# A graph network kernel: expert layer as one block, records moved between stages, queries spread earlier, semaphores cleared one stage later

## The diff under test

- The semaphores of a stage are cleared by POOL in the instruction stream behind the stage's block, with no block (and so no barrier) of its own, and their numbers come free one block later. The semaphores of POOL's DMAs come in two sets used in turn.
- `QueryRows` takes the spreading of the queries over the edges out of `edge_softmax`. It runs in the stage before (`mix0`'s first stage, and between lookup groups of `project_rows`) and leaves `S.q_row`.
- `RECS_AT` goes from (0, 60, 120, 144) to (30, 73, 116, 132): 30 record chunks are scattered in the last seven tiles of the first projection, 43, 43 and 16 in the softmaxes, and 284 in the expert layer. The records of the softmaxes are loaded one stage ahead.
- The expert layer is one block. Its weights load from the start of it; each expert's rows are turned before the second product of the expert before; the output bias moves from a matmul to the DVE that copies the output. POOL scatters 30 chunks at first, 218 beside the experts, and 36 behind the gather of the expert rows.
- `project_rows` uses three single PSUM banks for its rows in place of two pairs.

```diff
-RECS_AT = (0, 60, 120, 144)
+RECS_AT = (30, 73, 116, 132)
...
-        with nc.Block() as block:
-            @block.gpsimd
-            def _(pool):
-                if a.pool_dmas:
-
-                    pool.dma_reset()
-                for s in a.sems:
-                    pool.sem_clear(s)
+        if a.pool_dmas:
+            nc.gpsimd.dma_reset()
+            S.cleared.turn = 1 - S.cleared.turn
+        for s in a.sems:
+            nc.gpsimd.sem_clear(s)
+        S.cleared.later(a.held)
...
+class QueryRows:
...
+    def vector(self, dve, n):
...
+        if n == 0:
+            self.st = Steps(dve, self.step)
+            dve.wait_ge(self.landed, 16)
+            for x in range(H2):
+                dve.tensor_tensor_scan(flat(every[:, x]), flat(S.inside[:]),
+                                       self.rows[:, :, :, x].rearrange("c k j -> c (k j)"), 0.0, ALU.mult,
+                                       ALU.add).then_inc(self.filled, 1)
...
+        if n == 2:
+            dve.wait_ge(self.back, 1)
+            st(dve.tensor_copy(self.carried, self.back_ps))
+            for x in range(H2):
+                for k in range(KB):
+                    dve.scalar_tensor_tensor(every[:, x, k, :], S.first_run[:, k, :], self.carried[:, k, x:x + 1],
+                                             every[:, x, k, :], ALU.mult, ALU.add).then_inc(self.spread, 1)
...
@@ edge_softmax
-                dve.wait_ge(q_landed, 16)
-                for x in range(H2):
-                    dve.tensor_tensor_scan(flat(q_all[:, x]), flat(S.inside[:]),
-                                           q_rows[:, :, :, x].rearrange("c k j -> c (k j)"), 0.0, ALU.mult,
-                                           ALU.add).then_inc(q_filled, 1)
...
-                for x in range(H2):
-                    last = dve.tensor_tensor(qr[:, x], S.first_run[:],
-                                             carried_q[:, :, x].unsqueeze(2).broadcast_to([CK, KB, P]), ALU.mult)
-                st(last)
-                st(dve.tensor_tensor(q_all[:], q_all[:], qr, ALU.add))
...
-                st(dve.tensor_tensor(rowed[:], rows_ps[0:CK], q_all[:, 0:H], ALU.add))
+                st(dve.tensor_tensor(rowed[:], rows_ps[0:CK], S.q_row[:, 0:H], ALU.add))
...
@@ mix0, first stage, DVE
+                    query.vector(dve, 0)
                     dve.wait_ge(squared, NT)
...
+                    query.vector(dve, 1)
                     dve.wait_ge(logs, 2)
...
+                    for n in range(2, 5):
+                        query.vector(dve, n)
...
@@ gnn_first, POOL
+                    behind, each = NT - 7, -(-RECS_AT[0] // 6)
...
+                        if t == behind:
+                            pool.wait_ge(buckets.ready, 1)
+                        if t >= behind:
+                            first = (t - behind) * each
+                            records(pool, range(first, min(first + each, RECS_AT[0])))
...
@@ moe, POOL
+                pool.wait_ge(late_landed, 32)
+                records(pool, range(ROUTING_RECS))
+                pool.wait_ge(rows_ready, 1)
+                pool.wait_ge(zeroed, 16 * ZEROS)
+                for t in range(NT):
+                    pool.indirect_dma_start(buf, bass.IndirectOffsetOnAxis(ap=row_in[:, t:t + 1], axis=0), xl[:, t, :],
+                                            None, bounds_check=EX * SLOTS - 1, oob_is_err=False).then_inc(sent, 16)
+                middle = LATE - ROUTING_RECS - LAST_RECS
+                for e in range(EX):
+                    records(pool, range(ROUTING_RECS + e * middle // EX, ROUTING_RECS + (e + 1) * middle // EX))
+                    pool.wait_ge(out_copied, e + 1)
+                    pool.dma_start(ybuf[e * SLOTS:(e + 1) * SLOTS, :].rearrange("(r p) d -> p r d", p=P),
+                                   out[e % 2][:]).then_inc(stored[e % 2], 16)
...
+                for t in range(NT):
+                    pool.indirect_dma_start(y[:, t, :], None, ybuf, bass.IndirectOffsetOnAxis(ap=row_out[:, t:t + 1], axis=0)
+                                            ).then_inc(landed[t // PART], 16)
+                records(pool, range(LATE - LAST_RECS, LATE))
+                records.finish(pool)
...
@@ moe, PE
-                                pe.matmul(out_ps[:, r, 0:D], S.ones[0:1, :], b2s[s][:], start=False, stop=True
-                                          ).then_inc(out_mm[s], 1)
...
+                turn(0)
+                for e in range(EX):
+                    hide(e)
+                    if e + 1 < EX:
+                        turn(e + 1)
+                    put_out(e)
```

More of the change, by code:

```diff
@@ L124, in __call__, with __init__, block, later @@
         self.eng.wait_ge(self.sem, self.base + self.n)
+class Cleared:
+    def __init__(self):
+        self.waiting, self.blocks, self.turn = [], 0, 0
+        self.sets = []
+    def block(self, nc):
+        self.blocks += 1
+        return nc.Block()
+    def later(self, held):
+        self.waiting.append((self.blocks, held))
+    def free(self):
+        ready = [held for at, held in self.waiting if at < self.blocks]
+        self.waiting = [(at, held) for at, held in self.waiting if at >= self.blocks]
+        for held in ready:
+            held.close()
 class Alloc:
-    def __init__(self, nc, ctx, tag=""):
-        self.nc, self.ctx, self.tag, self.sems = nc, ctx, tag, []
+    def __init__(self, nc, ctx, cleared, tag=""):
+        self.nc, self.ctx, self.cleared, self.tag, self.sems, self.held = nc, ctx, cleared, tag, [], ExitStack()
         self.pool_dmas = False
@@ L188, in constants @@
     S.zeros = g.sb("zeros", [P, P + 1])
-    S.pool_dma = [g.sem(f"pool_dma{n}") for n in range(8)]
-    with stage(nc, "co_") as a, nc.Block() as block:
+    with stage(nc, S, "co_") as a, S.cleared.block(nc) as block:
         iota_i = a.sb("iota_i", [P, P], I32)
@@ L247, in edges @@
     S.carry_b = g.sb("carry_b", [HEADS, CH])
-    with stage(nc, "ed_") as a:
+    with stage(nc, S, "ed_") as a:
         pad_i = a.sb("pad_i", [1, 128], I32)
@@ L270, in edges @@
         ZW = zeros.shape[1]
-        with nc.Block() as block:
+        with S.cleared.block(nc) as block:
             @block.scalar
@@ L728, in __call__, with __init__, load, tensor @@
             pool.wait_ge(self.q_placed, 16 * len(self.tiles))
-def edge_softmax(nc, S, tag, q_at, H, weights=None, records=None):
+class QueryRows:
+    def __init__(self, S, a, H, q_at, room=None):
+        self.S, self.H, self.q_at = S, H, q_at
+        H2 = 2 * H
+        if room is None:
+            rows, every = a.sb("qr_rows", [CK, max(KB * P * H2, 3 * CH + KB * H2 + KB * P)]), a.sb("qr_all", [CK, KB * P * H2])
+            room = rows, every, rows
+        rows, every, room = room
+        self.rows = rows[:, 0:KB * P * H2].rearrange("c (k j h) -> c k j h", k=KB, j=P)
+        self.all = every[:, 0:KB * P * H2].rearrange("c (h k j) -> c h k j", h=H2, k=KB)
+        at = 0
+        self.end, self.run, self.into = (room[0:2 * HEADS, at + n * CH:at + (n + 1) * CH] for n in range(3))
+        at += 3 * CH
+        self.carried = room[:, at:at + KB * H2].rearrange("c (k h) -> c k h", k=KB)
+        at += KB * H2
+        self.other = room[:, at:at + KB * P].rearrange("c (k j) -> c k j", k=KB)
+        self.ps = a.ps("qr_ps", [P, 512])
+        self.back_ps = self.ps[0:CK, CH:CH + KB * H2].rearrange("c (k h) -> c k h", k=KB)
+        self.landed, self.filled, self.turned, self.linked, self.back, self.spread, self.step = (
+            a.sem("qr_" + n) for n in ("landed", "filled", "turned", "linked", "back", "spread", "step"))
+    def load(self, sp):
+        sp.dma_start(self.rows, self.q_at.rearrange("(k c j) h -> c k j h", k=KB, c=CK)).then_inc(self.landed, 16)
+    def vector(self, dve, n):
+        S, H, H2 = self.S, self.H, 2 * self.H
+        every = self.all
+        flat = lambda x: x.rearrange("c k j -> c (k j)")
+        fl4 = lambda m: m.rearrange("c h k j -> c h (k j)")
+        over = lambda m: flat(m).unsqueeze(1).broadcast_to([CK, H, KB * P])
+        if n == 0:
[5 more added lines that the diff above has]
+                                       ALU.add).then_inc(self.filled, 1)
+        st = self.st
+        if n == 1:
+            dve.wait_ge(self.turned, 1)
+            st(dve.tensor_copy(self.end[0:H2, :], self.ps[0:H2, 0:CH]))
+            st(dve.tensor_tensor_scan(self.run[0:H2, :], S.passes[0:H2, :], self.end[0:H2, :], 0.0, ALU.mult, ALU.add))
+            st(dve.memset(self.into[0:H2, :], 0.0))
+            dve.tensor_tensor(self.into[0:H2, 1:CH], self.run[0:H2, 0:CH - 1], S.linked[0:H2, 1:CH],
+                              ALU.mult).then_inc(self.linked, 1)
+        if n == 2:
[5 more added lines that the diff above has]
+                                             every[:, x, k, :], ALU.mult, ALU.add).then_inc(self.spread, 1)
+        if n == 3:
+            st(dve.tensor_scalar(self.other, S.type1[:], -1.0, 1.0, ALU.mult, ALU.add))
+            dve.wait_ge(self.spread, H2 * KB)
```

(113 more changed lines are left out.)

607 lines of the change are left out of this document (270 added, 337 removed).

## The computation

```python
# three graph attentions of layer 0 (4 heads, 4 heads, 1 head)
alpha = leaky_relu(out_i @ Q + out_j @ K, 0.2)     # per edge: the query of dst and the key of src
alpha = segment_softmax(alpha, dst, n)
...
# experts of layer 0: E = 8, C = 489 slots each, D = 256, F = 1024
logits = x @ gate_w + gate_b
idx = argmax(softmax(logits)); prb = the probability of idx
pos = position of the row within its expert; kept = pos < C
buf = zeros(E, C, D).at[idx, pos].set(x, mode='drop')
hmid = relu(einsum('ecd,edf->ecf', buf, w1) + b1)
ybuf = einsum('ecf,efd->ecd', hmid, w2) + b2
x = x + nan_to_num(ybuf[idx, min(pos, C - 1)] * (prb * kept))
...
# layer 1: a sum over edges whose rows are picked by src, so the edges are first sorted by src tile
output = segment_sum(adj_val * support[edge_col], edge_row)
```

## Where the time went without the edit

| stretch, us | what runs | POOL busy | DVE busy | PE busy |
|---|---|---|---|---|
| 190-440 | rows and queries of the first attention | 30.76 | 122.00 | 238.66 |
| 1010-1141 | first softmax, 60 record chunks | 88.00 | 96.44 | 26.59 |
| 1729-2041 | projection and 240 key chunks | 229.49 | 144.88 | 238.24 |
| 2041-2170 | second softmax, 60 record chunks | 88.41 | 96.44 | 15.97 |
| 2973-3029 | third softmax, 24 record chunks | 27.93 | 37.67 | 8.17 |
| 3614-3718 | routing, 40 record chunks | 69.91 | 18.52 | 31.17 |
| 3718-4037 | experts, 232 record chunks | 234.52 | 18.94 | 261.77 |
| 4037-4126 | gather and addition | 32.70 | 64.60 | 0.00 |

### Its profile

One profiled execution on the slowest core, in us unless ns is written; L12 is line 12 of the kernel. 1 busy time (PEld: TensorE's weight loads), 2 busy tenths in 40 slices (PEclk: granted clock), 3 DMA queues, 4 the chain that ended last, 5 costly groups with the idle time before them and its releaser, 6 DMA issues. The chain is left out here.

```text
span 5049.5 us, 70658 instructions
## 1 busy us (share of the span) xinstructions
PE 3411.2 (68%) x19402; PEld 2793.9 (55%) x19402; DVE 2672.6 (53%) x6370; ACT 1451.6 (29%) x3132; POOL 3038.4 (60%) x3068
## 2 busy tenths in 40 slices
PE   3896566627878697168886844444549718999879
PEld 2664455516777554067776743333425415777658
DVE  7462477677666164676663553333400065666567
ACT  0112233204444210034443002222201113666523
POOL 0014677667777577767775757777367722777720
PEclk9898799859999698589996765555569859999979
DMA  3122000016777443167775314222132122333310
GB/s 117 33 68 50 3 10 10 10 49 197 211 211 211 108 102 76 24 187 211 211 212 104 108 59 106 53 52 54 49 90 89 47 73 76 105 105 105 105 43 26
DMA packets 293747, 475.29 MB, mean 94 GB/s; under 512 B 125056, under 2 KB 174283, under 8 KB 292727
## 3 DMA queue, kind: packets, MB, share of 16 engines
q0 software_dynamic: 151008, 319.22, 23.8%
q1 hardware_dynamic: 126246, 132.76, 8.9%
q10 hardware_dynamic: 16130, 19.20, 1.2%
HBM read 406.90 MB, written 65.16 MB: 93 GB/s over the span
## 5 line engine op out<-in xcount | busy, mean ns | idle before, releaser
L1085 POOL DMA_INDIRECT a_x<-table,row_src x1248 | 1185.9, 950 | 435.7 <-issue 286.1
L1135 PE MATMUL a_sums<-a_mask,a_x 128*128 128x128 f32 x7488 | 1084.6, 301 | 512.7 <-issue 357.5
L1135 PEld LDWEIGHTS a_sums<-a_mask,a_x 128*128 128x128 f32 x7488 | 975.4, 209 | 622.3 <-issue 383.4
L721 POOL DMA_INDIRECT gn_ex<-k_tab,row_src x800 | 772.0, 965 | 304.4 <-issue 247.7
L1099 DVE SCALAR_TENSOR_TENSOR a_mask<-a_iota,rel,gn_ex 128x512 f32<-128x512 f32 (+1 forms) x1248 | 708.1, 609 | 1.2 <-issue 1.1
L1148 ACT COPY gn_h_t<-a_sums 128x508 f32 x832 | 485.9, 584 | 585.4 <-PE a_sums L1135 585.3
L986 POOL DMA_INDIRECT a_x<-support,la_s_row x464 | 443.4, 956 | 260.5 <-issue 139.5
L605 POOL DMA_INDIRECT s_rec<-mo_late_rec,mo_late_at x272 | 268.2, 986 | 156.6 <-issue 81.9
L1110 DVE TENSOR_TENSOR gn_h_t<-gn_h_t,a_sums 128x4 f32 x832 | 133.6, 161 | 356.9 <-ACT gn_h_t L1148 345.3
L1045 PE MATMUL a_sums<-a_x,a_mask 128*125 128x256 f32 x928 | 261.1, 408 | 56.0 <-DMA a_x<-support,la_s_row 50.4
L2195 PE MATMUL p_rows<-w_w,gn_h_t 128*125 128x512 f32 (+1 forms) x800 | 256.2, 486 | 43.0 <-PEq L156 43.0
(11 more groups left out here) (605 smaller groups left out, 6024.4 us busy)
## 6 DMA issues: line engine op xcount, KB each, us to landing
p_kl_lo<-lo_rows SPq DMA_DIRECT2D x112, 250.0 KB
a_x<-table,row_src POOLq DMA_INDIRECT x1248, 3.7
moe_w<-in_L_ffn_w SPq DMA_DIRECT2D x16, 1024.0 KB
gn_ex<-k_tab,row_src POOLq DMA_INDIRECT x800
table<-g1t_rows SPq DMA_DIRECT2D x50, 250.0 KB
table<-p_out ACTq DMA_DIRECT2D x50, 250.0 KB
a_x<-support,la_s_row POOLq DMA_INDIRECT x464, 2.8
h_old<-gn_h_t SPq DMA_DIRECT2D x1, 6250.0 KB, 20.4
```

Source lines behind the costliest of these rows:

```text
L721: pool.indirect_dma_start(S.k_edge[:, c, 0:self.H], None, self.k_tab, bass.IndirectOffsetOnAxis(ap=S.row_src[:, c:c + 1], axis=0)).then_in ...
L1085: pool.indirect_dma_start(x[v % BODY][:, u, :], None, table, bass.IndirectOffsetOnAxis(ap=S.row_src[:, c:c + 1], axis=0)).then_inc(landed[ ...
L1135: last = pe.matmul(sums[:, c % SUMS, h * P:(h + 1) * P], x[v % BODY][:, u, h * HID:(h + 1) * HID], mask[v % MASKS][:, u, h, :], start=True ...
```

## On the chip

Faster: a run takes 2.4% less time than it did.

The changed kernel took 4931.27 us (median of 4 runs, 4927.85 to 4939.97), the kernel before 5054.23 us beside it (5051.85 to 5062.2). The ratio is 0.9756, 95% interval 0.9742 to 0.977: 2.4% or 123 us faster, and 63 us slower than forecast. The profiled execution of the change took 4927.85 us.

What follows compares the result with a forecast made beforehand. POOL's indirect-DMA queue was taken to bound the four-head softmaxes and expert layer, DVE's chain the third softmax. Terms -96 - 17 - 46 - 35 + 10 = -184 us gave 4868 us, 8 times in 10 between 4805 and 4930.

Steps and rivals of the forecast that it cites:

- POOL's queue of record scatters sets a four-head softmax: Four-head softmaxes: POOL's indirect DMAs, 18 + 60 x 1.72 = 121 of 131 us, set the length; 131 to 83 us twice, -96.
- the prediction did name DVE's chain: Third softmax: DVE's chain of scans and waits sets it; without the query part 56 becomes 39 us, -17.
- the 96 + 17 = 113 us: Softmaxes: forecast savings of 96 us in the two four-head ones and 17 us in the third.
- the 82 us for POOL's queue: Four-head softmax after the change: with 43 chunks loaded ahead POOL needs about 43 x 1.72 + 8 = 82 us.
- some 75: Four-head softmax after the change: DVE needs some 75 us with its waits, less than POOL.
- Its own three terms for DVE (10, 9.6 and 20 us): Four-head softmax: DVE loses the query wait (10 us), eight scans (9.6 us) and work behind them (estimated 20 us).
- one block saves 46 us: Expert layer: POOL is longest; one block takes about 410 us from the start of the sends, against 456 before, -46.
- The sum of 410 us from the first send to the next stage: Expert layer in one block: POOL's time from the sends on, about 32 + 288 + 8 + 33 + 49 = 410 us.
- 2 to 4 us of a boundary: Stage boundaries: clearing block and barriers cost 2 to 4 us each; some 20 stages, half waiting on POOL anyway, -35.
- 6 us on the mixing stage for the queries: First stage of the mixing layer: query scans on DVE and their tail add 6 us.
- 4 us on the first projection for 30 chunks: First projection: 30 record chunks beside its last tiles add 4 us.
- cover the query work: Projection stages: key gathers cover the query work, with no time added for it in the sum.

## Afterwards

### Why the prediction was right and wrong

The forecast was 4868 us, with a range of 4805 to 4930; 4931.3 us were measured, from 5054.2 us before. The forecast gain was 184 us, and 123 came.

**Main cause, right in direction, wrong in mechanism.** The prediction said that POOL's queue of record scatters sets a four-head softmax (18 us of load and 60 chunks of 1.72 us in 131 us), so that 43 chunks loaded ahead would bring it to 83. The two stages did go from 129 to 84.7 us, but for another reason: DVE's chain of scans, multiplies and waits set them, and the change took its query part out (the spreading of the queries over the edges, moved into the stages before). With the query work alone put back, and the records left at 43, the softmaxes took 123.9, 125.0 and 51.9 us and the kernel 4994.6 us instead of 4931.3, with POOL idle for 48.87 us at the end of the first. This is the main cause of the measured outcome: the three softmaxes give 107 us of the 123, and the queries' move makes 95 us of that (63 us of the whole kernel, once its price in the other stages is paid). For the third softmax the prediction did name DVE's chain, and there 55.4 us became 36.7 for 39 forecast.

The step that failed is that POOL's queue sets a four-head softmax. It rested on reading 55.5 us of idle time ahead of POOL's record scatters, waiting for a load, as 18 us in each softmax. In the first of them the idle time was 25.07 us, and 21 of it had gone by in the mixing stage and the boundary behind it, where POOL had no more to do; the first record left 4 us after the softmax began. POOL ended its records 16 us ahead of DVE. That the 96 + 17 = 113 us came near was luck: the 82 us for POOL's queue happened to stand close to the chain that ends the stage, 84.5 us (1023.8 to 1108.2), for which the prediction had put some 75. Its own three terms for DVE (10, 9.6 and 20 us), taken off the chain of before (126 us, 1012.9 to 1139.0), would have given 86.

**The records' move counts only beside the queries'.** With 60, 60 and 24 chunks back in the softmaxes and the queries still ahead, the kernel took 4953.3 us: each four-head softmax 21 us longer, with DVE idle for 21.22 us behind its chain. Without the records' move POOL's queue outlasts the shortened chain. Without the queries' move it gave little: with 43 records and the queries in their old place the two four-head softmaxes took 123.9 and 125.0 us, for 128.8 and 129.0 with 60 records before, and some 2 us of each difference are the boundary.

**Experts: right mechanism, a term too large.** The prediction said that POOL is the longest engine in the expert layer and that one block saves 46 us. It saved 32.6 us (512.7 to 480.1) with 12 chunks more in it; against three stages with the same 284 chunks it saved 41 us. From the first send on, which is what the forecast summed, it saved 23 us (455 to 432.6, for 456 to 410); the other 10 came ahead of the sends, where 30 record chunks stand in place of 40, which the forecast left out. In the three-stage layer POOL stood idle for 40.1 us behind its gathers, while DVE finished the addition, and twice for about 10 us at boundaries; in the single block it issues 36 records behind the gathers, and DVE is idle for 22.14 us at the end instead. The sum of 410 us from the first send to the next stage was short by 22.6: 432.6 us were measured. The part beside the experts came out as forecast (296 us). The 25 sends took 37 us for 32 and the 25 gathers 41 us for 33, since the sum took their busy time without the 0.3 us of issue between two. The last 36 chunks and the end took 58 us for 49. POOL was the limit there, not PE, whose last output DVE had copied at 3854.9 us, 50 us ahead of POOL's last store.

**Boundaries: too large.** The prediction put 2 to 4 us of a boundary down to its clearing block, over some 20 boundaries of which half wait on POOL, 35 us in all. With the clearing blocks put back the kernel took 4945.2 us, 14 us more. At the two boundaries looked at, 3.8 us come off where other engines lead (5.5 to 1.7 us) and 0.2 us where POOL does (7.68 to 7.45), as it still makes every clear in its queue. The stages sum to 23 us for the blocks, of which the mixing stage gave 10 back.

**Added work: almost three times what was forecast.** The prediction put 6 us on the mixing stage for the queries, 4 us on the first projection for 30 chunks, and nothing on the later projections, whose key gathers would "cover the query work". The chunks cost 3 us. The queries cost 9 us in the mixing stage's first part, 12 us in the second projection (309.6 us without them, 321.9 with) and about 3 us in the third, counted from its first gather (199.6 and 202.7 us; 204 to 212 in the three other kernels that have them there, so this is the least certain term). In the second projection they don't hide, because they slow the very engine that they were to hide behind. Timeline of the changed kernel in the second projection:

```profile
1795.30 9.02 DVE L793 TENSOR_TENSOR_SCAN p_qr_all<-inside,p_qr_rows 104x512 f32<-104x512 f32 x8
...
1797.57 1.93 POOL L743 DMA_INDIRECT gn_ex<-k_tab,row_src  x1 [0.30 <-issue]
...
1804.26 0.94 POOL L743 DMA_INDIRECT gn_ex<-k_tab,row_src  x1 [0.30 <-issue]
...
1828.33 8.49 DVE L809 SCALAR_TENSOR_TENSOR p_qr_all<-first_run,p_qr_rows,p_qr_all 104x128 f32<-104x128 f32 x32
1829.25 1.03 POOL L743 DMA_INDIRECT gn_ex<-k_tab,row_src  x1 [0.31 <-issue]
1830.59 7.05 POOL L743 DMA_INDIRECT gn_ex<-k_tab,row_src  x1 [0.30 <-issue]
...
1837.94 0.94 POOL L743 DMA_INDIRECT gn_ex<-k_tab,row_src  x1 [0.30 <-issue]
```

A gather takes 0.94 us, but 1.93 us beside DVE's scans and 7.05 us beside its 32 multiply-adds, until these are over. Not every gather is caught: the one that began 0.9 us into that row took 1.03 us. POOL's busy time for the 240 gathers went from 229.5 to 242.6 us, 13 us, and the stage grew by 10 with POOL as its limit. The Trainium skill, page "SBUF — State Buffer", section "Who interferes with whom", says that a DVE instruction with two inputs in SBUF contends with a GpSimd instruction that reads SBUF, since its second input comes through a read interface that both share. The trace agrees in the main: scans, multiply-adds and the 104x2048 multiplies, all with two such inputs, stretch a gather (1.91 to 2.02 us beside the last), and it stays at 0.94 us beside the lookups that take one input from PSUM. Beside short scans of 8x416 with two such inputs it took 0.94 us once and 1.60 us once.

In sum, in us:

| part | forecast | measured |
|---|---|---|
| softmaxes | -113 | -107 |
| expert layer | -46 | -33 |
| added work (queries 9 + 12 + 3, chunks 3) | +10 | +27 |
| second part of the mixing stage | 0 | +7 |
| all other stretches, without the added work (the forecast's boundaries) | -35 | -18 |
| sum | -184 | -124 |

Of the last -18 us the clearing blocks account for about 9, by the run that put them back; the rest can't be assigned, as the 800 us of the second edge layer and the third projection vary by up to 7 us between kernels that don't differ in them (804.4 to 811.3). The two largest misses are of one size, 17 us: the added work, above all the price of the queries in the stages that took them in (24 us for 6), and the boundaries. The three single PSUM banks for the rows of the projections were not tried alone; with them and without the queries the second projection took 309.6 us for 311.8 before, and that difference holds a boundary too.

### What to carry to other kernels

Before a busy engine is taken for the limit of a stage, look at which engine's last instruction ends it: an engine that stands idle behind its last instruction there is not the limit, and idle time shown ahead of a stage's first instruction may lie mostly in the stage before. Work moved beside another engine hides only if the two don't contend: DVE operations with two SBUF inputs stretched POOL's indirect DMAs from 0.94 to 1.93 us and, in a dense row of short ones, to 7 us. Two queues in one stage are shortened together: here the records' move was worth 22 us once the queries were gone, and little beside them.

### What the runs showed that was not expected

Many short DVE operations in a row can hold POOL up to the end of the row. Beside 32 multiply-adds of 0.27 us one gather took 7.05 us in the second projection and one 7.12 us in the mixing stage; in the row of eight 1.2 us scans each gather came through in 1.93 us. It isn't a matter of short operations alone: beside three 104x2048 multiplies of 2.3 us in a row, a gather took 1.9 to 2.0 us in the change, but one took 5.02 us with the clearing blocks put back and one 4.35 us with the old expert layer.

The second part of the mixing stage, the same operations in every kernel here but for where its results are stored, took 412.8 and 413.3 us in the two kernels with clearing blocks and 418.7 to 420.4 us in the four without, at a lower granted clock. Windows of that stage, in the kernel before, in the change, and in the change with the blocks put back:

```profile
600.00:1013.00 413.00, 267.17 (x1651) 231.89 (x1652) 291.99 (x426) 120.86 (x276) 298.58 (x304) 0.90 0.09 10
```

```profile
604.00:1023.00 419.00, 279.05 (x1650) 243.03 (x1650) 291.37 (x425) 121.06 (x275) 299.90 (x304) 0.87 0.08 10
```

```profile
606.00:1019.00 413.00, 267.06 (x1650) 231.70 (x1650) 291.97 (x425) 120.49 (x275) 298.54 (x304) 0.90 0.08 10
```

PE is busy for 12 us more for the same matmuls, at a mean clock of 0.87 for 0.90; the others without blocks stood at 0.85 to 0.88. In stretches of 30 us the mean clock was mostly 0.94 in both (1 is the 2.4 GHz level, 0.5 the 1.2 GHz level); lower stretches, of 0.77 to 0.90, were more frequent in the change (six of thirteen, against four before). Why the clock is lower in the kernels without clearing blocks was not tried and stays open; with the queries put back it was lower as well (0.86), so they are not the reason.
